# Second layer of a mixture of experts as four 64x64 products, one step behind the first layer

### Which function is being tuned?

```python
def _L2_ffn_ref(features, router_w1, router_b1, router_w2, router_b2, expert_w1, expert_b1, expert_w2, expert_b2, expert_w3, expert_b3):
    E, D, H, TOP_K = (6, 64, 64, 2)
    rh = jax.nn.relu(features @ router_w1 + router_b1)
    expert_logits = jax.nn.softmax(rh @ router_w2 + router_b2, axis=-1)
    top_w, top_i = jax.lax.top_k(expert_logits, TOP_K)
    routing_weights = jax.nn.softmax(top_w, axis=-1)
    h1 = jax.nn.relu(jnp.einsum('bsd,edh->bseh', features, expert_w1) + expert_b1)
    h2 = jax.nn.relu(jnp.einsum('bseh,ehf->bsef', h1, expert_w2) + expert_b2)
    expert_out = jnp.einsum('bsef,efo->bseo', h2, expert_w3) + expert_b3
    sel = jnp.take_along_axis(expert_out, top_i[:, :, :, None], axis=2)
    return jnp.sum(sel * routing_weights[..., None], axis=2)
```

### What was edited?

The second layer's weights for the two experts of a pair are used as two 64x64 blocks, each on its own row half; for b = 0 they write to the column half of the same side, for b = 1 to the opposite one, so that the four products of a step lie on the four quarters of the array. For b = 1 the two experts therefore come out exchanged, and the bias, the third layer's weights and the gates' picks are laid out to match (`both_ways`). The second layer of step s-1 is issued in step s, behind the first layer of step s and the first piece of `prepare`, and ahead of the gates' spread and the third layer; `hid1` has two buffers for it. All four waits stand ahead of the four products, closed by an increment of a semaphore. On ScalarE the second layer's relu moves one step later too.

```diff
-        hid1 = sb("hid1", [P, 2, QN])
+        hid1 = sb("hid1", [P, 2, 2, QN])
...
-                    last = nc.tensor.matmul(chip.psum[64 * b:64 * b + 64, 5, 0:QN], op["f2_w3"][:, k * D:(k + 1) * D],
+                    last = nc.tensor.matmul(chip.psum[64 * b:64 * b + 64, 5, 0:QN], op["f2_w3"][:, (2 * k + b) * D:(2 * k + b + 1) * D],
...
+            def first(s, it, parity):
+                k, v = s % pairs, s // pairs
+                for b in range(2):
+                    half = slice(64 * b, 64 * b + 64)
+                    wait_step(pe, hid1_ready, earlier(s, 1, it), b)
+                    nc.tensor.matmul(chip.psum[:, b, 0:QN], op["f2_w1"][half, k * P:(k + 1) * P],
+                                     xn[half, parity, v, :], start=True, stop=True).then_inc(hid1_done[s][b], 1)
+
+            def second(at):
...
+                s, it = at
+                k = s % pairs
+                for b in range(2):
+                    wait_step(pe, hid1_ready, at, b)
+                    wait_step(pe, hid2_ready, earlier(s, 1, it), b)
+                pe.sem_inc(passed, 1)
+                for b in range(2):
+                    for e in range(2):
+                        to = 64 * (e ^ b)
+                        last = nc.tensor.matmul(chip.psum[to:to + 64, 2 + b, 0:QN],
+                                                op["f2_w2"][64 * e:64 * e + 64, k * P + 64 * e:k * P + 64 * e + 64],
+                                                hid1[64 * e:64 * e + 64, s % 2, b, :], start=True, stop=True)
+                    last.then_inc(hid2_done[s][b], 1)
+
             def body(it, parity, more):
                 for s in range(step_count):
-                    k, v = s % pairs, s // pairs
-                    for b in range(2):
-                        half = slice(64 * b, 64 * b + 64)
-                        wait_step(pe, hid1_ready, earlier(s, 1, it), b)
-                        nc.tensor.matmul(chip.psum[:, b, 0:QN], op["f2_w1"][half, k * P:(k + 1) * P],
-                                         xn[half, parity, v, :], start=True, stop=True).then_inc(hid1_done[s][b], 1)
+                    first(s, it, parity)
+                    if more:
+                        prepare(2 * s, it + 1, 1 - parity)
+                    second(earlier(s, 1, it))
                     spread_gates(earlier(s, gate_lag, it), 0)
                     third(earlier(s, sum_lag, it))
-                    if more:
-                        prepare(2 * s, it + 1, 1 - parity)
-                    for b in range(2):
-                        pe.wait_ge(hid1_ready[s][b], it + 1)
-                        wait_step(pe, hid2_ready, earlier(s, 1, it), b)
-                        nc.tensor.matmul(chip.psum[:, 2 + b, 0:QN], op["f2_w2"][:, k * P:(k + 1) * P],
-                                         hid1[:, b, :], start=True, stop=True).then_inc(hid2_done[s][b], 1)
                     spread_gates(earlier(s, gate_lag, it), 1)
...
+            def keep_second(at):
+                if at is None:
+                    return
+                s, it = at
+                k = s % pairs
+                for b in range(2):
+                    act.wait_ge(hid2_done[s][b], it + 1)
+                    wait_step(act, gated_ready, earlier(s, step_count, it), b)
+                    nc.scalar.activation(hid2[:, s, b, :], chip.psum[:, 2 + b, 0:QN], ACT.Relu,
+                                         bias=op["f2_b2"][:, 2 * k + b:2 * k + b + 1]).then_inc(hid2_ready[s][b], 1)
...
                         act.wait_ge(hid1_done[s][b], it + 1)
-                        nc.scalar.activation(hid1[:, b, :], chip.psum[:, b, 0:QN], ACT.Relu,
+                        wait_step(act, hid2_done, earlier(s, 2, it), b)
+                        nc.scalar.activation(hid1[:, s % 2, b, :], chip.psum[:, b, 0:QN], ACT.Relu,
                                              bias=op["f2_b1"][:, k:k + 1]).then_inc(hid1_ready[s][b], 1)
...
-                    for b in range(2):
-                        act.wait_ge(hid2_done[s][b], it + 1)
-                        wait_step(act, gated_ready, earlier(s, step_count, it), b)
-                        nc.scalar.activation(hid2[:, s, b, :], chip.psum[:, 2 + b, 0:QN], ACT.Relu,
-                                             bias=op["f2_b2"][:, k:k + 1]).then_inc(hid2_ready[s][b], 1)
+                    keep_second(earlier(s, 1, it))
...
+def both_ways(a):
+
+    n, _, width = a.shape
+    other = a.reshape(n, 2, 64, width)[:, ::-1].reshape(n, P, width)
+    return np.stack([a, other], axis=1).transpose(2, 0, 1, 3).reshape(P, -1)
```

More of the change, by code:

```diff
@@ L52 @@
           ("f2_rw1", 2 * R2), ("f2_rb1", 1), ("f2_rw2", 2 * E2), ("f2_rb2", 12 * E2), ("f2_rank", 6 * E2),
-          ("f2_w1", 3 * P), ("f2_b1", 3), ("f2_w2", 3 * P), ("f2_b2", 3), ("f2_w3", 3 * D), ("f2_b3", P), ("f2_pick", 2 * E2),
+          ("f2_w1", 3 * P), ("f2_b1", 3), ("f2_w2", 3 * P), ("f2_b2", 6), ("f2_w3", 6 * D), ("f2_b3", P), ("f2_pick", 2 * E2),
           ("a3_wq", P), ("a3_bq", 1), ("a3_wk", P), ("a3_bk", 1), ("a3_wv", P), ("a3_bv", P),
@@ L1740, in experts2 @@
             by_step, ("hid1_done", "hid1_ready", "hid2_done", "hid2_ready", "spread_done", "gated_ready"))
-        summed, h_ready = sem("summed"), sem("h_ready")
+        summed, h_ready, passed = sem("summed"), sem("h_ready"), sem("passed")
         def at_start(it):
@@ L1882, in _ @@
             for s in range(sum_lag):
+                if s == 0:
+                    second(earlier(s, 1, chip.quads // 2))
                 spread_gates(earlier(s, gate_lag, chip.quads // 2) if s < gate_lag else None, 0)
@@ L1950, in _ @@
             loop(act, body)
+            keep_second(earlier(0, 1, chip.quads // 2))
         @block.vector
@@ L2928, in pack_operands @@
         "f2_w1": twice(w["L2_ffn_expert_w1"].transpose(1, 0, 2).reshape(D, -1)),
-        "f2_b1": w["L2_ffn_expert_b1"].reshape(3, P).T, "f2_b2": w["L2_ffn_expert_b2"].reshape(3, P).T,
+        "f2_b1": w["L2_ffn_expert_b1"].reshape(3, P).T, "f2_b2": both_ways(w["L2_ffn_expert_b2"].reshape(3, P, 1)),
         "f2_b3": np.tile(diagonal(w["L2_ffn_expert_b3"], rows=E2)[0:2 * E2], (3, 1)),
-        "f2_pick": np.tile(np.eye(2 * E2).reshape(2 * E2, 2, 3, 2).transpose(0, 2, 1, 3).reshape(2 * E2, -1), (3, 1)),
+        "f2_pick": np.tile(np.stack([np.eye(2 * E2)[:, 0:E2].reshape(2 * E2, 3, 2), np.eye(2 * E2)[:, E2:].reshape(2 * E2, 3, 2)[:, :, ::-1]],
+                                    axis=2).reshape(2 * E2, -1), (3, 1)),
         "a3_wq": diagonal(w["L3_attn_Wq"].T), "a3_bq": twice(w["L3_attn_bq"][:, None]),
@@ L2954, in pack_operands @@
     parts["f2_w2"] = w2.transpose(1, 0, 2)
-    parts["f2_w3"] = w["L2_ffn_expert_w3"].reshape(3, P, D).transpose(1, 0, 2)
+    parts["f2_w3"] = both_ways(w["L2_ffn_expert_w3"].reshape(3, P, D))
     maps = {(0, 0): 0, (1, 0): 1, (0, 1): 2, (1, 1): 3, (3, 2): 4, (2, 3): 5, (3, 3): 6}
```

### What did one profiled run look like?

One profiled execution on the slowest core, in us unless ns is written; L12 is line 12 of the kernel. 1 busy time (PEld: TensorE's weight loads), 2 busy tenths in 40 slices (PEclk: granted clock), 3 DMA queues, 4 the chain that ended last, 5 costly groups with the idle time before them and its releaser, 6 DMA issues. The chain is left out here.

```text
span 4156.0 us, 63485 instructions
## 1 busy us (share of the span) xinstructions
PE 3653.7 (88%) x20652; PEld 2039.9 (49%) x20652; DVE 2105.0 (51%) x5202; ACT 2305.8 (55%) x6447; POOL 626.6 (15%) x885
## 2 busy tenths in 40 slices
PE   2579899999999998998989899998798899888998
PEld 1257533333333334663457633333477777774444
DVE  1357644444444443553457644444466666664444
ACT  0057645444544455664557655665477777774443
POOL 4611000000000000002311000000333333330000
PEclk8689999999999999998999999999899999999999
DMA  8810000000000000110000000000000000000000
GB/s 231 233 59 0 1 1 0 0 0 0 0 0 0 0 0 8 23 24 6 0 0 0 0 1 0 0 0 0 1 1 0 0 0 0 0 0 6 17 18 20
DMA packets 66593, 67.77 MB, mean 16 GB/s; under 512 B 47444, under 2 KB 62036, under 8 KB 66260
## 3 DMA queue, kind: packets, MB, share of 16 engines
q1 hardware_dynamic: 53078, 33.00, 3.4%
q0 software_dynamic: 6144, 20.98, 1.9%
q10 hardware_dynamic: 7296, 12.85, 1.1%
HBM read 54.22 MB, written 6.29 MB: 15 GB/s over the span
## 5 line engine op out<-in xcount | busy, mean ns | idle before, releaser
L1018 ACT ACTIVATE f_hid<-psum 128x384 f32<-128x384 f32 x1024 | 425.1, 493 | 390.9 <-PE psum L921 389.7
L1100 DVE TENSOR_TENSOR f_xg<-psum,f_xa 128x384 f32<-128x384 f32 x512 | 285.0, 557 | 462.7 <-PE psum L909 458.3
L935 PE MATMUL psum<-f_hid,weights_b_sbuf 128*64 128x384 f32 x2048 | 416.5, 485 | 0.0
L921 PE MATMUL psum<-f_xg,f_folded 64*128 64x384 f32 x2048 | 400.6, 510 | 0.0
L2453 POOL TENSOR_SCALAR a_query_b<-a_query,weights_c_sbuf 128x384 f32<-128x384 f32 x256 | 314.0, 1244 | 488.9 <-DVE a_query L2362 488.9
L2328 ACT ACTIVATE a_prob<-psum,a_peak 128x192 f32<-128x192 f32 x768 | 312.3, 446 | 13.5 <-DVE a_peak L2407 13.5
L2204 PE MATMUL psum<-a_key,a_query_b 128*128 128x192 f32 x1536 | 279.5, 332 | 6.5 <-issue 6.2
L921 PEld LDWEIGHTS psum<-f_xg,f_folded 64*128 64x128 f32 x2048 | 176.7, 186 | 196.8 <-issue 128.6
L2204 PEld LDWEIGHTS psum<-a_key,a_query_b 128*128 128x128 f32 x1536 | 252.9, 191 | 41.2 <-issue 24.5
L909 PE MATMUL psum<-f_parts_t,f_pick 96*64 96x384 bf16 x1024 | 180.7, 349 | 67.1 <-DVE f_xg L1100 57.5
L909 PEld LDWEIGHTS psum<-f_parts_t,f_pick 96*64 96x64 bf16 x1024 | 57.0, 106 | 360.2 <-DVE f_xg L1100 213.7
(11 more groups left out here) (292 smaller groups left out, 7340.6 us busy)
## 6 DMA issues: line engine op xcount, KB each, us to landing
emb_image<-images ACTq DMA_DIRECT2D x8, 1568.0 KB, 20.2
emb_image<-images SPq DMA_DIRECT2D x8, 1568.0 KB, 16.8
a_z<-a_o SPq DMA_DIRECT2D x256, 24.0 KB
weights_c_sbuf<-pack_c SPq DMA_DIRECT2D x1, 4415.0 KB, 13.4
out<-f_tokens SPq DMA_DIRECT2D x64, 64.0 KB, 1.7
weights_b_sbuf<-pack_b SPq DMA_DIRECT2D x1, 2498.5 KB, 13.2
emb_gathered<-neighbours,emb_index POOLq DMA_INDIRECT x128, 7.2
out<-f_tokens SPq DMA_DIRECT2D x64, 32.0 KB, 1.9
```

What stands on the lines that cost most here:

```text
L921: nc.tensor.matmul(chip.psum[:, 2 * (e % 2) + b, 0:QN], folded[half, e * F0:(e + 1) * F0], xg[half, e % ring, :], start=True, stop=True).t ...
L935: last = nc.tensor.matmul(chip.psum[64 * b:64 * b + 64, 4, 0:QN], op["f0_w2"][:, e * D:(e + 1) * D], hid[:, e % ring, b, :], start=False, ...
L1018: last = nc.scalar.activation(hid[:, e % ring, b, :], chip.psum[:, 2 * (e % 2) + b, 0:QN], ACT.Relu)
L1100: nc.vector.tensor_tensor(xg[:, e % ring, :], chip.psum[:, 5, 0:QN], xa[:, u, :], ALU.mult).then_inc(xg_ready[e], 1)
```

### What were the times without the change?

| | before |
|---|---|
| time, median of 3 | 4156.46 us (4152.86 to 4158.32) |
| the profiled execution's own time | 4157.77 us |
| its span in the profile | 4156.0 us |
| TensorE matmul busy, whole span | 3653.7 us (88%) |
| ScalarE / VectorE busy, whole span | 2305.8 us (55%) / 2105.0 us (51%) |
| the touched stage (first to last matmul of the hidden layers) | 2394 to 2927 us of the span |

### What was expected?

TensorE was taken to set the pace in the second mixture of experts, busy for 501 of 570 us. The sum was 4156 - 55 (quarters) - 5 (order, net) = 4096 us, with a range of 4060 to 4132 us.

### Faster or slower?

Change in run time: -2.3%.

| | before | after |
|---|---|---|
| time, median | 4156.1 us (4 runs, 4152.86 to 4158.32) | 4061.27 us (4 runs, 4059.1 to 4064.08) |
| ratio, 95% interval | | 0.9773 [0.9759, 0.9788] |
| profiled execution: time, span | 4157.77, 4156.0 us | 4064.08, 4062.3 us |
| the stage: first start of the first layer to the start of the last third layer | 534.1 us | 434.9 us |

The kernel is 94.8 us faster. The stage itself lost 99.2 us; it starts 4.9 us later in the span of after (2396.8 us; 2391.9 before, 2 us ahead of the 2394 us given further up).

What follows compares the result with a forecast made beforehand.

Steps and rivals of the forecast that it cites:

- The quarters: Second layer: four products run side by side on TensorE, 0.82 instead of 1.39 us, 96 x 0.57 = 55 us less.
- The order: Preparation and second layer ahead of the first spread hide most gate latency; after returning waits, 5 us net gain.
- Waits that would come back ahead of the second spread: Only the third layer stands between a step's two spreads; 10 to 30 us return as waits, above all in VectorE's selection.
- The other side: Second layer: quarters run two at a time, about 1.4 us; spread waits cost 20 us; 4176 us; chance of slower 0.08.

### Why the direction was right and the gain larger than forecast

The prediction was 4096 us with a range of 4060 to 4132 us; the kernel took 4061.27 us, inside by 1.3 us, and one of its four executions (4059.1 us) lies below the range. The direction was right for the reasons given, but that the time lies inside the range is luck: the gain was forecast at 60 us and was 94.8 us, because one term of the sum was put far too low.

The main cause has two parts, and a good deal of the gain comes only with both. With the new order alone, the second layer again as full 128x128 products, the kernel went from 4157.8 to 4111.3 us, 46 us; the four quarters on top of it brought 50 us more, to 4061.3 us. With the quarters alone in the old order it took 4148.6 us, 9 us less than before. So some 40 of the 95 us need both.

**The quarters: right, and nearly rightly sized.** The step was that the four products run side by side, so that the second layer costs as much as the first (0.82 instead of 1.39 us), 55 us in all. It costs 0.80 us in the trace after. The 1.39 us came from one of the shorter steps: with full products in the new order, the clock full, the mean was 1.46 us. From there the group lost 61 us over the stage (140.2 to 79.3 us); 8 us came back behind the third layer (81.8 to 89.9 us), in waits ahead of the second spread, and the kernel won 50 us. That the products must stand on four different quarters was shown by putting both batches on the same two: 1.44 us for each second layer, and 4105.0 us. In "TensorEngine Tiling (Array Packing)", section "Key Properties", the Trainium skill says that tiles operate independently, and that different tiles can load weights and multiply in parallel. This case's traces agree: eight instructions in 0.80 us on four quarters, in 1.44 us on two.

**The order: the term that was mis-sized.** The prediction took 5 us as the net gain of moving work between the first layer and the first spread. Alone it gives 46 us. The two sides of the sum were these. Waits that would come back ahead of the second spread were put at 10 to 30 us; the time behind the third layer grew by 12 us (77.7 to 89.9 us), so that was fair. What was hidden was put too low. The prediction counted on most of the wait for the turned gates, and its rows (46 us for these gates, 94 us for VectorE's products) count a wait once for the weight load and once for the matmul. Counted once, TensorE waited 20.8 us for the turned gates and 19.8 us for the products in the kernel before, nearly all ahead of the first spread; with the order alone 7.0 us of both were left, 33.6 us less, and after the whole change 15.4 us. The rest of the 46 us is clock, as told below. With preparation and second layer there, ScalarE's copying of the turned gates, which left TensorE idle for 1.26 us in a turn, is over before it is asked for. To have the second layer a step late, but in its old place, gave turns of the same length at the full clock as not having it late at all, 29.6 to 30.0 us: the place wins the time, and the lag is what lets the products stand there. The new place without the lag was not run.

**What the prediction did not have: the clock.** The waits of 0.74 and 1.26 us, close to one another in each turn, are where the granted clock fell from full to half in the kernel before, in 6 of 15 turns (in the first of them behind a single wait of 1.65 us at the same place); by the length of its turns this cost at least 12 us. With shorter second layers in the old order it fell in 9 of 15 turns and for longer (mean granted clock from 2400 to 2820 us of the span 0.92, where it was 0.97 before and 0.99 after the change) and cost at least 38 us, so that the quarters alone brought 9 us. With added products in these two waits, which took no delay away, the same kernel ran at 0.9887 of the time before instead of 0.9974, and the turns of up to 37.8 us shrank to 31.3 us at most. After the change the 1.26 us are gone, and between the stage's beginning and its last few microseconds the granted clock stays full. At the full clock the two parts nearly add up: a turn takes 32.4 us before, 30.2 us with the order alone, 29.8 us with the quarters alone and 27.0 us with both, over 16 turns 35, 42 and 86 us less. That the quarters alone show 9 of their 42 us is mostly the clock's doing, and why it fell more often with shorter products stays open.

**The other side.** The strongest way to a slower kernel was named as quarters that run only two at a time, with the second layer at 1.4 us and 4176 us in all. Its mechanism is what two shared quarters show (1.44 us), yet even that kernel took 4105.0 us, because the order wins 46 us without any help from the quarters. The 20 us that it put on the waits between the two spreads did not come either: the time behind the third layer was 80.6 us, 3 us more than before. So the rival's price was wrong as well, by the same mis-sized term.

### What carries over to other kernels?

In an engine that works in program order, look where it asks for something that another engine has only just been given, and put independent work between; here that was worth as much as halving the largest group. A group made shorter is worth its saving only if the waits around it do not grow into stretches at half clock, so read the granted clock stretch by stretch beside the waits. Small products gain by standing on different parts of the array and not by being small: exchanging the two experts for one batch was what brought the other two quarters into use.

### What did the runs show of the hardware that was not expected?

Idle times as short as 0.74 and 1.26 us, with 1.2 us of other products between them, were followed by a clock at half for stretches of about 3 to 21 us. This did not happen in every turn. Between the first and the last turn of the kernels with these waits, every fall began in them or within 1 us behind them; in the kernel with the waits filled with products, five short falls began at another such pair, of 0.5 to 0.7 and 0.7 to 0.9 us. In the changed kernel and with the order alone, where the 0.74 us stand without a second wait close behind, no fall began from the first turn until the stage ran out. In the kernel with the quarters alone the second layer took 1.56 instead of 0.88 us after a fall. Keeping TensorE busy with useless products in these waits made that kernel about 0.9% faster. What decides in which turns the clock falls stays open.
